# Attention scores of two heads in turn on separate row tiles, and reciprocals spread by transposes

### Which function is being tuned?

```python
Q = split_heads(queries @ Wq.T + bq)
K = split_heads(keys @ Wk.T + bk)
V = split_heads(values @ Wv.T + bv)
e = jnp.einsum('bhmd,bhnd->bhmn', Q, K)
a = jax.nn.softmax(e, axis=-1)
O = jnp.einsum('bhmn,bhnd->bhmd', a, V)
return O.reshape(b, m, H * DH) @ Wo.T + bo
# L2: where(mask, -1e15, scores) before the softmax
```

### What was edited?

The packed layers (L0, L2, L3) compute the scores of two heads in one go. The products alternate between the rows of the one head and of the other, each with its own banks; L0 and L3 have three partial products per head instead of two over copied rows, L2 has two as before, on 32 rows instead of 128 rows with zeros. The copies by DMA and the zeroing are gone, and the splits are one instruction each. On odd steps the transposes go first, then the scores of the next two steps, and ScalarE and VectorE copy out first. R0 and R1 become transposes, in L1 too.

```diff
-                    Q = sb(nm + "_Q", [P, B, nh, TB], F32R, own)
-                    K = sb(nm + "_K", [P, B, 1 if att.twice else nh, 2, SK], F32R, own)
+                    Q = sb(nm + "_Q", [P, B, 1 if att.twice else 2, TB], F32R, own)
+                    K = sb(nm + "_K", [P, B, 2, SK], F32R, own)
...
-                    def copy_rows(b, n_split):
-                        sp.wait_ge(qk_split, n_split(1))
-                        for h in range(nh):
-                            sp.dma_start(Q[other_rows[h], b, h, :].bitcast(F32), q_low[own_rows[h], :].bitcast(F32)).then_inc(qk_copied, 16)
...
-                                last = nc.tensor.matmul(FB[:, q * P:(q + 1) * P],
-                                                        rexp[:, q].rearrange("p h r -> p (h r)"), ident[:],
-                                                        start=True, stop=True)
+                                last = nc.tensor.transpose(FB[:, q * P:(q + 1) * P],
+                                                           rexp[:, q].rearrange("p h r -> p (h r)"), ident[:])
...
+                    def pair_scores(s, b):
+
+                        t = s // nh
+                        products = [(0, 0), (0, 1)] if att.twice else [(0, 0), (1, 0), (0, 1)]
+                        for n in range(SK // N):
+                            for m, (i, j) in enumerate(products):
+                                for two in range(2):
+                                    r = own_rows[(s + two) % nh]
+                                    last = nc.tensor.matmul(S[two][n][:, :], Q[r, b, i, t * P:(t + 1) * P],
+                                                            K[r, b, j, n * N:(n + 1) * N],
+                                                            start=(m == 0), stop=(m == len(products) - 1))
+                                    if n == SK // N - 1 and m == len(products) - 1:
+                                        last.then_inc(scores_ready, 1)
...
                         for s in range(steps):
-                            if s + 1 < steps:
+                            if att.packed:
+                                if s % 2:
+
+                                    transposes(ph, s)
+                                    pe.wait_ge(scores_free, count(ph, steps, s + 1))
+                                    if s + 1 < steps:
+                                        pair_scores(s + 1, b)
+                                    elif kind != "last":
+                                        pe.wait_ge(qk_split, count(ph, 3, 6))
+                                        pair_scores(0, 1 - b)
+                            elif s + 1 < steps:
...
-                            transposes(ph, s)
+                            if not (att.packed and s % 2):
+                                transposes(ph, s)
...
                         for s in range(steps):
+                            if att.packed and s % 2:
+                                evacuate(ph, s)
                             if s + 1 < steps:
                                 exps(ph, s + 1, s + 1)
...
+                            if att.packed and s % 2:
+                                evacuate(ph, s)
                             if s + 1 < steps:
                                 maxes(ph, s + 1, s + 1, b)
```

More of the change, by code:

```diff
@@ L363, in attention @@
                         low_row_i = sb(nm + "_low_row_i", [P, 1], I32, own)
-                    else:
-                        q_low = sb(nm + "_q_low", [P, TB], F32R, own)
                 else:
@@ L373, in attention @@
                 own_rows = [slice(h * rows, (h + 1) * rows) for h in range(nh)]
-                other_rows = own_rows[::-1]
-                copies = 16 * 2 * (1 + SK // N)
                 V = sb(nm + "_V", [P, B, SKT, cols], F32, own)
@@ L401, in attention @@
                 near_ready = shared("att_near_ready")
-                low_chain = shared("att_low_chain")
                 qk_split = shared("att_qk_split")
-                qk_copied = shared("att_qk_copied")
                 mask_loaded = shared("att_mask_loaded")
@@ L459, in _ @@
                         load_wqk(sp, 1)
-                        copy_rows(0, lambda i: i)
                         def phase(ph, b):
                             kind = ph[0]
-                            if kind != "last":
-                                copy_rows(1 - b, lambda i: count(ph, 3, 3 + i))
                             if kind == "mid" and ph[2] == 2:
@@ L582, in scores @@
                     def scores(ph, s, b):
-                        t, h = s // nh, s % nh
                         for n in range(SK // N):
[L586 to L592, removed]
+                            for c in range(ncc):
+                                last = nc.tensor.matmul(S[s % 2][n][:, :], Q[:, b, c, s * P:(s + 1) * P],
+                                                        K[:, b, c, n * N:(n + 1) * N],
                                                         start=(c == 0), stop=(c == ncc - 1))
                         last.then_inc(scores_ready, 1)
+                    def pair_scores(s, b):
[10 more added lines that the diff above has]
+                                        last.then_inc(scores_ready, 1)
                     def pv(ph, hf, b, part, parts):
@@ L642, in phase @@
                                 pe.wait_ge(scores_free, count(ph, steps, s))
[L644 to L649, removed]
+                                pe.wait_ge(fill_taken, fills_before(att, ph, att.index(kind, ("K", ncc - 1, 1)) + 1))
                                 scores(ph, 0, 1 - b)
@@ L667, in phase @@
                                 fill(ph, f, k, 1 - b)
-                            transposes(ph, s)
-                    if not att.packed or att.twice:
+                            if not (att.packed and s % 2):
+                                transposes(ph, s)
+                    if not att.packed:
                         pe.wait_ge(q_zeroed, 1)
@@ L674, in _ @@
                     pe.wait_ge(fill_taken, len(att.projections))
-                    if att.twice:
+                    if att.packed:
                         pe.wait_ge(qk_split, 3)
-                    elif att.packed:
-                        pe.wait_ge(qk_copied, copies)
-                    scores(None, 0, 0)
+                        pair_scores(0, 0)
+                    else:
+                        scores(None, 0, 0)
                     phases(phase, pe)
@@ L720, in take @@
                             act.wait_ge(fill_taken, n)
-                            for h, r in enumerate([slice(0, P)] if att.twice else own_rows):
-                                last = nc.scalar.copy(K[r, b, h, 0, cut], k_raw[r, cut])
-                            last.then_inc(k_high, 1)
+                            nc.scalar.copy(K[:, b, 0, cut], k_raw[:, cut]).then_inc(k_high, 1)
                         elif f[0] == "K":
@@ L761, in phase, with evacuate @@
                                     take(f, fills_before(att, ph, k + 1), 1 - b)
[L762 to L767, removed]
+                            if not (att.packed and s % 2):
+                                evacuate(ph, s)
+                    def evacuate(ph, s):
+                        hf, h, q = s // half, s % nh, s // nh % 2
+                        act.wait_ge(tr_ready, count(ph, 2 * steps, 2 * s + 1))
+                        if s % half == 0 and ph[0] != "first":
+                            act.wait_ge(pv_ready, count(ph, 2, hf - 1))
+                        nc.scalar.copy(probT[:, hf, h, 0:4, q * P:(q + 1) * P],
+                                       TR[0][:, :].rearrange("p (k q) -> p k q", q=P)).then_inc(evac_act, 1)
                     def high_parts(dst, src, lo, hi):
@@ L797, in _ @@
                         dve.wait_ge(low_row_made, 3)
-                        nc.vector.memset(Q[:].bitcast(F32), 0.0).then_inc(q_zeroed, 1)
-                        dve.wait_ge(q_zeroed, 1)
                     elif att.packed:
                         pass
-                    elif ncc == 1:
-                        nc.vector.memset(Q[:], 0.0).then_inc(q_zeroed, 1)
-                        dve.wait_ge(q_zeroed, 1)
                     else:
@@ L867, in take_q @@
                             last = nc.vector.tensor_scalar(q_off[:], q_near[:], low_row[:, 0:1], None, ALU.mult)
-                        for h, r in enumerate([] if att.twice else own_rows):
-                            last = nc.vector.tensor_copy(Q[r, b, h, :], q_raw[r, :])
+                        else:
+                            last = nc.vector.tensor_copy(Q[:, b, 0, :], q_raw[:])
                         last.then_inc(q_high, 1)
@@ L940, in phase, with evacuate @@
                                 normalise(count(ph, 2, 1), fills_before(att, ph, names.index(("R0",)) + 1))
[L941 to L946, removed]
+                            if not (att.packed and s % 2):
+                                evacuate(ph, s)
```

(18 more changed lines are left out.)

### Where does the old version spend its time?

One profiled execution on the slowest core, in us unless ns is written; L12 is line 12 of the kernel. 1 busy time (PEld: TensorE's weight loads), 2 busy tenths in 40 slices (PEclk: granted clock), 3 DMA queues, 4 the chain that ended last, 5 costly groups with the idle time before them and its releaser, 6 DMA issues. The chain is left out here.

```text
span 2639.0 us, 41083 instructions
## 1 busy us (share of the span) xinstructions
PE 2217.5 (84%) x14210; PEld 1697.2 (64%) x14211; DVE 1319.0 (50%) x2410; ACT 1027.8 (39%) x1808; POOL 469.8 (18%) x476
## 2 busy tenths in 40 slices
PE   4999999992983875899999744899999997688974
PEld 3777777762872554566666533677777775578964
DVE  5565655553223455576777532555565565431111
ACT  3555555541321122555555402455555553110100
POOL 2222222212002000221111011322222221300002
PEclk8999999995997987999999856899999998799987
DMA  5111121213124000000000022111111111312131
GB/s 183 47 49 47 47 49 49 49 29 122 67 70 147 0 3 27 8 1 10 2 7 2 1 80 86 47 49 48 48 48 48 44 45 48 133 41 84 70 133 62
DMA packets 82464, 140.34 MB, mean 53 GB/s; under 512 B 12458, under 2 KB 51378, under 8 KB 78898
## 3 DMA queue, kind: packets, MB, share of 16 engines
q1 hardware_dynamic: 78552, 128.92, 16.3%
q0 software_dynamic: 3840, 10.49, 1.2%
HBM read 77.90 MB, written 19.53 MB: 37 GB/s over the span
## 5 line engine op out<-in xcount | busy, mean ns | idle before, releaser
L945 DVE COPY L_probT<-psum 128x512 f32<-128x512 f32 x392 | 271.0, 691 | 379.1 <-PE psum L629 378.1
L587 PE MATMUL psum<-L_K,L_Q 128*128 128x512 f32 x1536 | 449.1, 414 | 3.6 <-DMA L_K<-L_K 2.1
L744 ACT ACTIVATE L_prob<-psum,L_negmax 128x1024 f32<-128x1024 f32 x256 | 285.4, 1115 | 424.7 <-DVE L_negmax L831 424.6
L629 PE MATMUL psum<-ident,L_prob 128*128 128x128 f32 x3136 | 423.0, 278 | 18.8 <-ACT L_probT L766 12.9
L629 PEld LDWEIGHTS psum<-ident,L_prob 128*128 128x128 f32 x3136 | 340.1, 141 | 151.1 <-issue 110.7
L605 PE MATMUL psum<-L_probT,L_V 128*64 128x256 f32 (+2 forms) x3200 | 387.1, 392 | 4.3 <-ACT L_probT L766 4.3
L831 DVE TENSOR_REDUCE L_negmax<-psum 128x1 f32<-128x1024 f32 x256 | 313.3, 1224 | 52.7 <-PE psum L587 43.9
L587 PEld LDWEIGHTS psum<-L_K,L_Q 128*128 128x128 f32 x1536 | 260.7, 190 | 37.6 <-issue 2.2
L605 PEld LDWEIGHTS psum<-L_probT,L_V 128*64 128x64 f32 (+2 forms) x3200 | 170.4, 130 | 164.2 <-issue 95.9
L766 ACT COPY L_probT<-psum 128x512 f32<-128x512 f32 x392 | 227.5, 580 | 47.9 <-PE psum L629 42.2
L991 POOL TENSOR_TENSOR L_K<-L_k_raw,L_K 64x512 fp32r<-64x512 f32 (+1 forms) x144 | 183.3, 1273 | 264.3 <-ACT L_K L722 259.2
(11 more groups left out here) (319 smaller groups left out, 2799.5 us busy)
## 6 DMA issues: line engine op xcount, KB each, us to landing
L_K<-L_K SPq DMA_DIRECT2D x128, 256.0 KB, 3.5
L3f_up_sb<-in_L3f_up SPq DMA_DIRECT2D x8, 1888.0 KB
L_Q<-L_q_low SPq DMA_DIRECT2D x64, 128.0 KB, 2.3
L0f_up_sb<-in_L0f_up SPq DMA_DIRECT2D x8, 1024.0 KB
L3f_down_sb<-in_L3f_down SPq DMA_DIRECT2D x8, 944.0 KB
L_wqkv<-in_L_wqkv SPq DMA_DIRECT2D x20, 256.0 KB, 3.2
L_mraw<-in_L_mask SPq DMA_DIRECT2D x2, 2048.0 KB, 10.3
by_slot<-zeros SPq DMA_DIRECT2D x1, 3072.0 KB, 17.7
```

The source lines that it names most:

```text
L587: last = nc.tensor.matmul(S[s % 2][n][:, :], Q[:, b, h, t * P:(t + 1) * P], K[:, b, 0 if att.twice else h, part, n * N:(n + 1) * N], start ...
L629: last = nc.tensor.transpose(TR[i][:, j * P:(j + 1) * P], prob[:, s % 2, kt * P:(kt + 1) * P], ident[:])
L744: nc.scalar.activation(prob[:, s % 2, :], SPAN[s % 2], ACT.Exp, bias=negmax[:, s:s + 1], accum_out=sums[:, s:s + 1]).then_inc(prob_ready, 1)
L945: nc.vector.tensor_copy(probT[:, hf, h, 4:8, q * P:(q + 1) * P], TR[1][:, :].rearrange("p (k q) -> p k q", q=P)).then_inc(evac_dve, 1)
```

### How fast was the old version?

| | before |
|---|---|
| time, median of 3 | 2639.59 us (2636.71 to 2640.03) |
| profiled execution, span | 2639.0 us |
| TensorE busy | 2217.5 us, 84% |
| VectorE busy | 1319.0 us, 50% |
| ScalarE busy | 1027.8 us, 39% |
| GpSimd busy | 469.8 us, 18% |
| mean granted TensorE clock | 0.910 of full speed |

### Did it help?

The kernel now needs 9.7% more time.

The changed kernel takes 2897.3 us (2886.6 to 2908.8, 4 runs) against 2639.8 us (2636.7 to 2644.4): a ratio of 1.0975 with a 95% interval of 1.0934 to 1.1016. That is 257 us slower, where 60 us were forecast.

What follows compares the result with a forecast made beforehand. TensorE was taken to bound L0 and L3. From 2640 us, less 70 for row tiles and 28 for spreading, plus 90 for copy waits and 65 for L2, came 2697, say 2700 us, range 2610 to 2770.

Steps and rivals of the forecast that it cites:

- The way to a slower kernel: Whole kernel: second transposes waiting for the first's copies, plus a chain in L2, outweigh the gains; chance of slower 0.74.
- The order in L0 and L3: L0 and L3: second transposes wait for the first head's copies, 2.8 us in each of 32 phases, 90 us lost.
- Row tiles: L0 and L3: two row tiles side by side take 0.55 us off each of 128 pairs, 70 us gained.
- Spreading by transposes: L0 and L3: spreading reciprocals by transposes gains about 14 us in each, 28 us.
- Row copies and splits "off the path": L0 and L3: removed row copies and halved splits of K and Q lie in slack, so no gain was counted.
- L2, a loss of 65 us: L2: the new order makes a chain of 7.4 us per pair against 6.44, over 64 pairs 65 us lost.
- Row tiles in turn: Alternative case: the row tiles run one after the other instead of side by side, giving 2800 us; no chance of its own.

### Why was the prediction wrong?

The main cause of the measured outcome is the order of issue. With the new order alone, on full products and with everything else as before, the kernel took 2959.5 us, 320 more than before; the rest of the change gives about 60 of that back. Scores of two heads fill both pairs of score banks, so they can only be issued when both exponentials are done (in L2 both maxima) and, as the program stands, behind the second transposes. TensorE no longer has the next step's scores to fill the wait for this step's maximum, exponential and copies.

The way to a slower kernel was forecast, and the trace has both parts of it: second transposes that wait for the copies of the first (TensorE's wait for ScalarE's copies rose from 12.9 to 124.6 us), and a chain in L2. The sizes failed, and 2897.3 us lies outside 2610 to 2770. In the three packed stages the sum had 57 us, and the profiled executions show 270. The 213 us between them are 84 in what the order costs L0 and L3, 46 in what was to be gained there, and 83 in L2.

- **The order in L0 and L3, 90 us for the wait on the copies: too small.** The order alone costs 89 us in L0 and 85 in L3, 174 together. The wait for the copies was sized about right: 0.57 to 0.65 us where the forecast had 0.6, and with a part of the weighted sums put between the two transposes L0 and L3 won back 24 and 23 us. What was missed is what else had lain behind the scores that moved. The last weighted sum of a half and the first of the next now have only one output product between them, and this waits for the normalising (in half of the cases ScalarE empties the bank of the fills just as late): 20.6 us of idle in L0 and as much in L3. The projection of K stands right behind the spreading of the reciprocals and waits for the bank that they share: 6.5 us in each.
- **Row tiles, a gain of 70 us: too large.** Two tiles do run side by side: 12 products took 1.59 us, where one after the other at the 0.23 us of a product they would take 2.8. The Trainium skill, "TensorE: Matmul & The Clock Gate", section "Measured speedup vs the span model", reports 3.07 times for four tiles of 32 rows. No run here packs four tiles at a time; for two tiles of 64 rows it is about 1.7 times. But the block starts 1.04 us after the transposes where full products start after 0.82 to 0.88, and the first product of a projection behind it takes 0.33 us instead of 0.23. The sum had no such price for the change of tile shape. Against the order alone, whose 8 full products took 1.91 to 2.03 us, a pair gains 0.27 us where a weighted sum follows the scores, and 0.07 us or less where a projection does. That is about 0.4 us a phase, some 12 us in L0 and L3 together, an estimate from the two timelines.
- **Spreading by transposes, a gain of 28 us: too large.** The pair of products took 0.55 us from its start to the next group's, the pair of transposes 0.28 to 0.36. With two in each of the 32 phases of L0 and L3 that is at most 17 us. It was not run by itself.
- **Row copies and splits "off the path": right for the kernel before, not in the new order.** TensorE had been 99% busy in L0 and L3 and hardly ever waited for them; GpSimd lost 154 us of work, and DMA went from 140 to 99 MB. But once TensorE waits for ScalarE's copies, what stands ahead of a copy counts. The rounding of K is one instruction of 0.62 us in the changed kernel and two with 1.25 us together in the order-alone kernel, and the second transposes behind it begin 1.42 us after the first instead of 2.13. The sum had nothing for this; it makes about 11 us in each of L0 and L3, nearly as much as the tiles and the spreading together. These three gains, 12, 17 and 23 us, make up the 52 us by which L0 and L3 are shorter than with the order alone; the 52 are measured, the shares are read from start to start in the two timelines.
- **L2, a loss of 65 us: too small, it lost 148.** Two things failed. One is the silent assumption of a full clock: the idle time that the chain gives TensorE brought the granted clock from 1.00 to 0.84, and a pair at the lower level took 10.36 us where the same pair took 7.32 with the clock up. With products that nobody reads in the gaps the clock was 0.98 and L2 43 us shorter. The other is the chain, forecast at 7.4 us for a pair (its own terms make 61 us, not 65): with the clock at 0.98 the mean pair took 8.1, which leaves 105 of the 148 us to the chain. A part of that is a projection that waits 2.35 us in each phase for ScalarE to copy the reciprocals out of the shared bank, 0.2 us in the kernel before.
- **Products on 32 rows in L2** were taken as free of cost, as there are as many as before. In the old order they cost 39 us against full rows, 450.9 to 411.8 us, 0.23 us for each of 128 blocks at full clock. In the changed kernel they run side by side, 8 in 1.13 us, as long as 4 of one head by themselves, and only their later start stays: 0.17 us in each of 64 pairs, 11 us at most, an estimate and a part of the chain's share.
- **Row tiles in turn** were to give 2800 us. By the terms of the forecast, 12 products of 0.25 us for 8, that case is a loss of 128 us in place of the gain of 70, so near 2895 us. The measured 2897.3 us is no sign of it: the 12 products took 1.59 us and not 3.

### What carries over to other kernels?

Before two steps are joined into one block of products, ask what the second block did for the waits of the first: here the scores issued one step ahead covered the maximum, the exponential, the copies and the normalising, and taking them away cost 320 us where all else in the change gave back 60. A stage in which TensorE is busy nearly all of the time at full clock can lose twice when a chain opens gaps in it, once by the gaps and once by the clock. Work on another engine that was off the path comes onto it when TensorE begins to wait for that engine: halving ScalarE's rounding was worth about as much as either of the two changes made for TensorE. Small row tiles pay only where enough products stand together: each change between 128-row and smaller products costs, so a block of four single products lost 0.23 us, while a block of twelve in two tiles won 0.27 us at best and next to nothing with a projection behind it.

### What did the runs show of the hardware?

- The change of tile shape has a price that can be seen from start to start: scores on 128 rows begin 0.82 to 0.88 us after the transposes' start, on 32 or 64 rows 0.99 to 1.04 us.
- Two tiles of 64 rows gave 12 products of 512 columns in 1.59 us, about 1.7 times the rate of one after the other. On 32 rows 8 products of two heads in turn took 1.13 us, as long as 4 of one head.
- L2 took 561.8 us with full products at a clock of 0.94 and 560.2 with the scores in about half the time at 0.84. That the lower clock took back what the shorter block saved fits these numbers; no run tests it by itself.
- More products made a stage faster: 456 unread ones in L2 took 43 us off it.
